# Updated rows kept on chip, normed rows stored turned, experts in steps of four tiles, a packed count

### What is the reference?

```python
x = x + _L0_gnn_ref(_layernorm(x), src, dst, edge_weight, W, b)            # 12500 nodes, 256 wide
x = x + _L0_ffn_ref(_layernorm(x), ...)                                    # 8 experts, capacity 1954 rows
x = x + _L1_gnn_ref(_layernorm(x), edge_index, edge_weight, 12500, ...)    # sums, batch norm, relu
x = x + _L1_ffn_ref(_layernorm(x), ...)                                    # attention over 131072 edges gives
                                                                           # scores; 2 of 4 experts are mixed
def _L1_ffn forward(x, edge_index, ...):
    h = (x_flat @ W_gat).reshape(M, HEADS, NUM_EXPERTS)
    e = leaky_relu(a_src[src] + a_dst[dst])
    ...                                        # softmax over the edges of each node, scores, top 2, w
    for ei in range(NUM_EXPERTS):
        g = jnp.where(topk_i == ei, w, 0.0).sum(-1)
        hh = gelu(x @ W1[ei] + b1[ei])         # 256 -> 512
        out = out + g[..., None] * (hh @ W2[ei] + b2[ei])
```

### What was edited?

- `run_experts`: in the fourth block of each expert the first matmuls and the relu cover 417 slots (what is left of the capacity of 1953) in place of 512; the load of the second offsets goes ahead of the weights, and TensorE waits for their split form only before the first result.
- `normalize_nodes`: the new rows replace the sums on chip; only the last 28 tiles are stored to HBM. The normed rows are stored in turned form, in pieces of four tiles, from the tiles that the attention weights are multiplied with.
- `attend`: loads turned rows by four tiles, so no transposes and no copies of them; hidden layers in 100 steps over 512 columns (two of the old steps at once; the last four over 256), results still by two tiles (196). The one-hot tiles are made from bf16 inputs, innermost six fields together, in two instructions of 128x768 in place of one of 128x1536 with an f32 input; the counting matmul has its operands the other way round, with 98 columns streamed, both operands strided by six elements. The bases of the counts are found by two matmuls without a last transpose. Buffers are placed in the part of the sums' memory that is free.
- `mix_experts`: results are loaded by two tiles into seven buffers (before: by seven tiles into three); the rows are mixed in place, and only the 28 stored tiles are loaded.

```diff
+QUAD = 4
+QUADS = -(-TILES // QUAD)
+KEEP = 10 * GROUP
@@ run_experts
+    slots_of = lambda g: min(W, CAP - g % BLOCKS * W)
                     if g == 0:
+                        sp.dma_start(b2_all[:, :, :], b2.unsqueeze(0).to_broadcast([3, EXPERTS, D])).then_inc(b2_in, 16)
                         load_weights(0)
-                        sp.dma_start(b2_all[:, :, :], b2.unsqueeze(0).to_broadcast([3, EXPERTS, D])).then_inc(b2_in, 16)
-                pe.wait_ge(b2_done, 1)
-                            ins = nc.tensor.matmul(hid_ps[h % HB][:, :], w1s[n][:, c, fc * P:(fc + 1) * P], xt[g % 2][:, c, :], start=c == 0, stop=c == 1)
+                            ins = nc.tensor.matmul(hid_ps[h % HB][:, 0:wide], w1s[n][:, c, fc * P:(fc + 1) * P], xt[g % 2][:, c, 0:wide], start=c == 0, stop=c == 1)
+                        if m == 0:
+                            pe.wait_ge(b2_done, 1)
@@ normalize_nodes
-                    sp.dma_start(xn[g, :, :, :], x[g % B][:, :, :]).then_inc(x_stored[g % B], 16)
+                    if g * GROUP >= KEEP:
+                        sp.dma_start(xl[g - KEEP // GROUP, :, :, :], group(g)).then_inc(x_stored, 16)
-                    sp.wait_ge(normed, (g + 1) * GROUP)
-                    sp.dma_start(fn[g, :, :, :], f[g % 2][:, :, :]).then_inc(f_stored[g % 2], 16)
+                            sp.wait_ge(copied, end)
+                            sp.dma_start(f_turned[q, :, :, 0:(end - q * QUAD) * P], xt[q % 2][:, :, 0:(end - q * QUAD) * P]).then_inc(f_stored[q % 2], 16)
-                    link(nc.vector.scalar_tensor_tensor(xg, part[g % 2][:, :, :], 0.0, xg, ALU.max, ALU.add))
+                    link(nc.vector.scalar_tensor_tensor(group(g), part[g % 2][:, :, :], 0.0, x[g % B][:, :, :], ALU.max, ALU.add))
@@ attend
-        hot = s.sb("hot", [P, 2, COLS, 2, P], BF16)
+        hot = s.sb("hot", [P, 4, P, COLS], BF16)
+        places = spare[:, 24 * D:24 * D + P * COLS // 2].bitcast(BF16).rearrange("p (n j) -> p n j", n=P)
-                        h = hot[:, g % 2, c % COLS, :, :]
-                        ins = nc.tensor.matmul(count_ps[0:TILES, 0:P], h[:, 0, 0:TILES], h[:, 1, :], start=c == 0, stop=c == GCH - 1)
+                        h, j = hot[:, g % 2 * 2 + c % COLS // 3, :, :], 2 * (c % 3)
+                        ins = nc.tensor.matmul(count_ps[:, 0:TILES], h[:, :, j + 1], h[:, 0:TILES, j], start=c == 0, stop=c == GCH - 1)
-                            ins = nc.tensor.transpose(ft_ps[:, d, q * P:(q + 1) * P], x[k2 % 3][:, q, d * P:(d + 1) * P], k.ident[:, :])
-                                ins = nc.tensor.matmul(hid_ps[m % 3][:, c, :], w1[:, e, d, fc * P:(fc + 1) * P], ft[k2 % 2][:, d, :], start=d == 0, stop=d == 1)
+                            ins = nc.tensor.matmul(hid_ps[m % HB][:, 0:cols_n], w1[:, e, d, fc * P:(fc + 1) * P], ft[n // GEXP % 2][:, d, 0:cols_n], start=d == 0, stop=d == 1)
-                    nc.scalar.activation(ft[k2 % 2][:, :, :], ft_ps[:, :, :], ACT.Copy).then_inc(copied, 1)
+                link(v.tensor_copy(places[:, :, :], bc(k.iota[:, :], COLS)))
-                        v.tensor_tensor(hot[:, n % 2, 0:c, :, :], bc(bc(k.iota[:, :], 2, 1), c, 1), bc(fields[:, at:at + c, :], P, 3),
-                                        ALU.is_equal).then_inc(hot_done, 1)
+                        for at in cols(n)[::3]:
+                            c = min(3, GCH - at)
+                            ins = v.tensor_tensor(hot[:, n % 2 * 2 + at % COLS // 3, :, 0:2 * c], places[:, :, 0:2 * c],
+                                                  bc(fields[:, at:at + c, :].rearrange("p c d -> p (c d)"), P, 1), ALU.is_equal)
+                        ins.then_inc(hot_done, 1)
@@ mix_experts
-        made = [s.sb(f"made{n}", [P, GROUP, E * D], F32) for n in range(YB)]
+        made = [s.sb(f"made{n}", [P, 2, E * D], F32) for n in range(YB)]
-                    nc.tensor.matmul(out, k.ident[:, :], rows[g % XB][:, j, :], start=True, stop=False)
+                    nc.tensor.matmul(out, k.ident[:, :], x[:, t, :], start=True, stop=False)
```

More of the change, by code:

```diff
@@ L1445, in normalize_nodes @@
         f = [s.sb(f"f{b}", [P, GROUP, D], F32) for b in range(2)]
-        xt = [s.sb(f"xt{b}", [P, 2, P], F32) for b in range(2)]
+        xt = [s.sb(f"xt{b}", [P, 2, QUAD * P], F32) for b in range(2)]
         stats, mv = s.sb("stats", [P, GROUP, 6], F32), s.sb("mv", [P, 2, GROUP, 2], F32)
@@ L1451, in normalize_nodes @@
         out_ps = [s.ps(f"out_ps{b}", [P, 512]) for b in range(2)]
-        loaded, x_stored = ([s.sem(f"{n}{b}") for b in range(B)] for n in ("loaded", "x_stored"))
+        loaded, x_stored = [s.sem(f"loaded{b}") for b in range(B)], s.sem("x_stored")
         f_stored = [s.sem(f"f_stored{b}") for b in range(2)]
@@ L1657, in _, with attend @@
                 link(nc.vector.tensor_copy(fields[:, :, 1], wide[:, :]))
-def attend(nc, k, a, table, words, src, dst, fields, res, last_i, f, ys):
+def attend(nc, k, a, table, words, src, dst, fields, res, last_i, f_turned, ys, spare, hid):
     W, S, B = HEADS * GEXP, HEADS * GEXP + HEADS, GWIDE
     FAR = -1e30
[L1671 to L1674, removed]
+    FC, HB = GHID // P, 4
+    STEPS, HALVES, PIECES = -(-TILES // QUAD) * GEXP, TILES // 2 * GEXP, 4
+    pairs_of = lambda n: range(2 * (n // GEXP), min(2 * (n // GEXP) + 2, TILES // 2))
+    half_at = lambda n: 2 * n if n <= STEPS - GEXP else 2 * (STEPS - GEXP) + n - (STEPS - GEXP)
+    halves = [(n, k2, h) for n in range(STEPS) for h, k2 in enumerate(pairs_of(n))]
+    assert len(halves) == HALVES and all(halves[half_at(n)][0] == n for n in range(STEPS))
+    wide = lambda n: 2 * P * len(pairs_of(n))
+    due = lambda b: HALVES * (b + 1) // GBLOCKS + 1
     yv = ys.rearrange("(k q p) (e d) -> k e p q d", q=2, p=P, e=GEXP)
     with Stage(nc) as s:
-        flag, start = s.sb("flag", [P, GREC], I32), s.sb("start", [P, GREC], F32)
-        cont, far = s.sb("cont", [P, GBLOCKS, B + 1], F32), s.sb("far", [P, GBLOCKS, B + 1], F32)
-        led = s.sb("led", [P, GREC], F32)
+        y_all = s.sb("y_all", [P, 3, 2, D], F32)
+        y = [y_all[:, n, :, :] for n in range(3)]
+        flag = hid[1][:, :, :].rearrange("p c t -> p (c t)")[:, 0:GREC].bitcast(I32)
+        led = y_all[:, :, :, :].rearrange("p n q d -> p (n q d)")[:, 0:GREC]
+        start = s.sb("start", [P, GREC], F32)
+        cont, far = s.sb("cont", [P, GBLOCKS, B + 1], F32), s.sb("far", [P, B + 1], F32)
         first, none, has, fix, away, spot = (s.sb(n, [P, 1], F32) for n in ("first", "none", "has", "fix", "away", "spot"))
         fix_i, spot_i = s.sb("fix_i", [P, 1], I32), s.sb("spot_i", [P, 1], I32)
-        ends, base = s.sb("ends", [P, P], F32), s.sb("base", [P, 1], F32)
+        ends = s.sb("ends", [P, TILES], F32)
         begun = s.sb("begun", [P, GROWS], F32)
@@ L1717, in attend @@
         spared = s.sem("spared")
-        own, chain, freed, shifted, exped, made, run, based, ended, turned, tail_done, tail_turned, tail_exp, tail_exped, joined_done, carried, row_in, row_exp, row_exped, row_done, row_out = (
-            s.sem(n) for n in ("own", "chain", "freed", "shifted", "exped", "made", "run", "based", "ended", "turned", "tail_done", "tail_turned", "tail_exp",
+        own, chain, freed, shifted, exped, made, run, based, tail_done, tail_turned, tail_exp, tail_exped, joined_done, carried, row_in, row_exp, row_exped, row_done, row_out = (
+            s.sem(n) for n in ("own", "chain", "freed", "shifted", "exped", "made", "run", "based", "tail_done", "tail_turned", "tail_exp",
                                "tail_exped", "joined_done", "carried", "row_in", "row_exp", "row_exped", "row_done", "row_out"))
@@ L1761, in _ @@
                 load(1)
-                for n in range(STEPS):
-                    if n % GEXP == 0 and n // GEXP + 2 < TILES // 2:
-                        load(n // GEXP + 2)
+                for m, (n, k2, h) in enumerate(halves):
+                    if h == 0 and n % GEXP == 0 and 2 <= n // GEXP + 1 < QUADS:
+                        load(n // GEXP + 1)
                     for b in range(GBLOCKS):
-                        if due(b) + PIECES - 1 == n:
+                        if due(b) + PIECES - 1 == m:
                             store_block(b)
-                    sp.wait_ge(y_taken, n + 1)
-                    sp.dma_start(yv[n // GEXP, n % GEXP, :, :, :], y[n % 3][:, :, :]).then_inc(y_out[n % 3], 16)
+                    sp.wait_ge(y_taken, m + 1)
+                    sp.dma_start(yv[k2, n % GEXP, :, :, :], y[m % 3]).then_inc(y_out[m % 3], 16)
                 for b in range(GBLOCKS):
-                    if due(b) + PIECES - 1 >= STEPS:
+                    if due(b) + PIECES - 1 >= HALVES:
                         store_block(b)
@@ L1775, in _ @@
                 for n in range(3):
-                    sp.wait_ge(y_out[n], len(range(n, STEPS, 3)) * 16)
+                    sp.wait_ge(y_out[n], len(range(n, HALVES, 3)) * 16)
             @block.tensor
@@ L1796, in hidden @@
```

(113 more changed lines are left out.)

146 lines of the change are left out of this document (61 added, 85 removed).

### What did one profiled run look like?

How to read it: one execution, slowest core, us unless ns; L and a number is a source line. 1 busy time by engine, 2 the same in 40 slices (tenths; PEclk the granted TensorE clock), 3 DMA queues, 4 the chain that set the end, 5 groups by cost and what they waited for, 6 DMA issues and landing times. The chain is left out here.

```text
span 8308.0 us, 93765 instructions
## 1 busy us (share of the span) xinstructions
PE 5608.3 (68%) x21790; PEld 4404.8 (53%) x21790; DVE 4724.5 (57%) x8956; ACT 3743.3 (45%) x9836; POOL 5122.6 (62%) x4772
## 2 busy tenths in 40 slices
PE   5555555555567999944455555555566999999957
PEld 4344444444454666633344444444455888777846
DVE  6455555655677999937544444444566544444334
ACT  3566666666541222213366666666632322222224
POOL 4777777777732222233477777777744777777761
PEclk9777777777758999977677777777775999999978
DMA  5334434333331111134333333333336222222247
GB/s 149 107 112 114 114 114 114 109 102 101 97 106 55 54 51 41 46 87 155 107 102 103 103 103 104 103 103 104 100 87 174 62 60 57 55 59 56 63 136 267
DMA packets 537128, 817.36 MB, mean 98 GB/s; under 512 B 123182, under 2 KB 407963, under 8 KB 536507
## 3 DMA queue, kind: packets, MB, share of 16 engines
q0 software_dynamic: 200736, 454.79, 20.8%
q1 hardware_dynamic: 335872, 356.58, 13.4%
HBM read 606.08 MB, written 206.47 MB: 98 GB/s over the span
## 5 line engine op out<-in xcount | busy, mean ns | idle before, releaser
L825 PE MATMUL part<-rows,spread 128*128 x6656 | 2285.0, 518 | 1763.8 <-SPq L765 1562.7
L825 PEld LDWEIGHTS part<-rows,spread 128*128 128x128 f32 x6656 | 1755.2, 270 | 2291.1 <-issue 1926.7
L804 DVE TENSOR_TENSOR agg<-agg,part 128x256 f32 x3328 | 1403.1, 422 | 1887.4 <-PE part L825 1555.7
L787 POOL DMA_INDIRECT rows<-f,row x1568 | 1571.8, 1002 | 515.3 <-issue 477.7
L787 POOL DMA_INDIRECT rows<-h,row x1568 | 1536.5, 980 | 506.5 <-issue 477.7
L844 ACT ACTIVATE spread<-iota,place 128x128 f32<-128x128 f32 x3328 | 1016.9, 388 | 1547.6 <-PE part L825 1450.3
L1731 POOL DMA_INDIRECT rows<-gat,src x1122 | 1260.8, 1124 | 342.1 <-issue 342.1
L850 ACT ACTIVATE spread<-spread,weight 128x128 f32<-128x128 f32 x3328 | 1017.3, 388 | 13.7
L1806 PE MATMUL hid_ps<-ft,w 128*128 128x256 f32 x3136 | 740.1, 389 | 66.2 <-ACT hid L1863 50.1
L1816 PE MATMUL y_ps<-w,hid 128*128 128x256 f32 x3136 | 716.2, 382 | 0.0
L397 POOL COPY spare<-pay 128x1024 f32<-128x1024 f32 x105 | 222.5, 2119 | 762.3 <-DVE pay L384 505.7
(11 more groups left out here) (386 smaller groups left out, 6189.7 us busy)
## 6 DMA issues: line engine op xcount, KB each, us to landing
x<-x SPq DMA_DIRECT2D x56, 896.0 KB, 9.0
expert_rows<-y SPq DMA_DIRECT2D x196, 256.0 KB, 2.3
made<-expert_rows SPq DMA_DIRECT2D x14, 3584.0 KB, 17.5
rows<-f,row POOLq DMA_INDIRECT x1568, 2.8
rows<-h,row POOLq DMA_INDIRECT x1568, 2.8
rows<-gat,src POOLq DMA_INDIRECT x1122, 2.4
xbuf<-zero SPq DMA_DIRECT2D x128, 128.0 KB
x<-xbuf SPq DMA_DIRECT2D x32, 512.0 KB, 4.9
```

The costliest lines, as they stand in the source:

```text
L787: pool.indirect_dma_start(out=rows[:, u, :], out_offset=None, in_=table, in_offset=bass.IndirectOffsetOnAxis(ap=q.row[:, c:c + 1], axis=0) ...
L804: nc.vector.tensor_tensor(sum_t, sum_t, part[:, p % NB, 0:D], ALU.add).then_inc(added, 1)
L825: nc.tensor.matmul(part[:, p % NB, 0:D], spread[:, p % (2 * BANKS), :], row_p, start=True, stop=True).then_inc(multiplied, 1)
```

### How long did it take before?

| | us |
|---|---|
| time before, median of 3 runs (8285.89 to 8293.02) | 8292.18 |
| the profiled execution's own time | 8310.17 |
| its span | 8308.0 |
| TensorE busy in the span | 5608.3 (68%) |
| VectorE busy | 4724.5 (57%) |
| ScalarE busy | 3743.3 (45%) |
| GpSimd busy | 5122.6 (62%) |
| HBM read / written, MB | 606.08 / 206.47 |

### What did the forecast say?

It took the attention stage as bound by two chains, with GpSimd's gathers ending it, and the first experts as bound by TensorE. 8292 - 120 - 36 - 5 - 4 = 8127 us, range 8070 to 8210.

### Did it help?

New time over old: 0.9855, so faster.

The changed kernel takes 8169.51 us (8164.11 to 8178.54, 4 runs) against 8291.06 us (8285.89 to 8293.02, 4 runs): ratio 0.9855, 95% interval [0.9838, 0.9873], 121.5 us faster.

| us | before | after | difference |
|---|---|---|---|
| up to the first experts' first matmul | 2557.9 | 2536.2 | -21.7 |
| from there to `normalize_nodes` | 3518.9 | 3503.1 | -15.8 |
| `normalize_nodes` | 276.0 | 275.2 | -0.8 |
| table | 25.7 | 25.7 | 0.0 |
| `attend` | 1636.6 | 1544.3 | -92.3 |

What follows compares the result with a forecast made beforehand.

Steps and rivals of the forecast that it cites:

- main cause: Attention stage: the 1.75 us one-hot instruction stalls GpSimd's gathers, about 1.1 us in each of 171 steps, 185 us in all.
- GpSimd's gain: Attention stage: packed bf16 halves cut the stall to about 0.4 us a step; gathers end near 7860, 120 us earlier.
- The step that failed: Attention stage: TensorE ends 120 to 150 us earlier, near 7830, so the gathers' -120 us stands.
- Hidden matmuls: Attention stage, TensorE: 1568 matmuls in 512-column form, 437 ns against 236 ns for 256 columns, save 55 us.
- Leaving transposes: Attention stage, TensorE: forty-nine turns of 0.60 us leave, 30 us.
- Counting: Attention stage, TensorE: fewer counted columns help it end earlier; no separate size given.
- prediction's way to a slower kernel: Attention stage: strided operands lengthen 1024 counting matmuls and weight loads by 0.2 us each; about 8315 us; slower 0.03.
- Waits: Attention stage, TensorE: part of the 50 us wait for ScalarE goes.
- First experts: Stage bound by TensorE: 256 matmuls lose 95 of 512 columns, 21 us; most of the 19.7 us offsets wait goes: -36 us.
- Normalizing and mixing: Normalizing stage: stores leave, but VectorE hardly waits for them, -5 us; mixing stage: gate stops stay, fewer bytes give 4 us.

### Why was the prediction right in its time and wrong in part of its account?

**The main cause holds.** 92.3 of the profiled 131.2 us come from the attention stage, and there from the one-hot instruction. Before, one VectorE instruction of 1757 ns in each of 171 steps stalled GpSimd's 1,122 indirect table loads, whose mean span was 1124 ns; the last load ended the stage. The rows of the kernel before show how:
```profile
6926.53 0.94 POOL L1731 DMA_INDIRECT rows<-gat,src  x1 [0.31 <-issue]
6926.68 1.76 DVE L1963 TENSOR_TENSOR hot<-iota,fields 128x1536 bf16<-128x1536 f32 x1
6927.78 1.48 POOL L1731 DMA_INDIRECT rows<-gat,src  x1 [0.30 <-issue]
...
6930.64 1.76 DVE L1963 TENSOR_TENSOR hot<-iota,fields 128x1536 bf16<-128x1536 f32 x1
6930.82 2.40 POOL L1731 DMA_INDIRECT rows<-gat,src  x1 [0.30 <-issue]
```
The load that began 0.15 us before the instruction took its usual 0.94 us; the two that began under it ended 0.82 us after its end. So did, within 0.01 us, nine in ten of the 178 loads that began so between 6400 and 7790 us, and nine in ten of the loads that met no one-hot instruction took 0.94 to 0.96 us. Two packed bf16 instructions of 555 ns bring the loads' mean span to 975 ns. With the old one-hot tiles (one instruction, f32 input, contiguous columns for TensorE) put back into the changed kernel and all else left, it took 8268.9 us, 0.39% under the kernel before instead of 1.45%, and the stage 1633.5 us, as long as before within 3.1 us.

**GpSimd's gain was sized too low.** The table loads were expected to end 120 us earlier in the stage, from a stall of 0.4 us a step. They end 140 us earlier (1464 us after its begin instead of 1604): the stall is 0.18 us, since a load that begins under one of two short instructions is held only to the end of that one. With both joined into one of 961 ns the stall was 0.41 us, the prediction's figure. Of GpSimd's gain TensorE took back some: with the counting made cheaper (contiguous columns streamed) the last table load starts 169 us earlier than before (1434 us after the stage's begin instead of 1603). In the changed kernel GpSimd waited 30.4 us for buffers that VectorE frees, and VectorE for TensorE's results.

**The step that failed: TensorE would end 120 to 150 us earlier and so not cap the gain.** It ended 75 us earlier (its last expert matmul starts 1510 us after the stage's begin instead of 1585), 46 us behind the table loads, and set the end. That is why the stage gave 92 and not 120 us or more. The terms:

- Hidden matmuls, expected -55 us. They were priced at 236 ns for 256 columns against 437 ns for 512, busy time over count. The 236 ns came from a stage in which TensorE had waits and a clock of 0.98, and held the pipelined tail of each group of 16; with the packed tiles and count alone put into the kernel before, the same matmuls took 227 ns. The 437 ns came from another stage, with almost no waits. In one timeline of the kernel after the two forms stand side by side, each with the group that follows it:
```profile
7801.86 7.03 PE L1808 MATMUL hid_ps<-agg,w 128*128 128x512 f32 x16
...
7808.72 7.07 PE L1819 MATMUL y_ps<-agg,hid 128*128 128x256 f32 x32
...
7815.63 3.62 PE L1808 MATMUL hid_ps<-agg,w 128*128 128x256 f32 x16
...
7819.08 3.19 PE L1819 MATMUL y_ps<-agg,hid 128*128 128x256 f32 x14
```
  From start to the next group's start the wide form takes 6.86 us and the narrow one 3.45 us, 6.90 us twice: 0.04 us saved in four tiles and an expert, 4 us in 96 such. By spans (7.03 against twice 3.62) it would seem 0.2 us, 20 us in all, but the tails overlap the next group.
- Leaving transposes, expected -30 us. Steps of four tiles and turned rows together shortened TensorE's time from stage begin to its last expert matmul by 24 us (1534 us in the kernel before with the packed tiles and count alone, 1510 us in the changed one), so some 20 us are the transposes'.
- Counting, expected a little cheaper. It cost 78 us more (86.5 to 164.5 us busy), for the streamed operand has a step of six elements. This was the prediction's way to a slower kernel, at 0.2 us a matmul; it came true with 0.076 us, and the sum had nothing for it. With contiguous columns streamed in the changed kernel, which makes the counts wrong but keeps their number, the counting took 75.4 us and the whole kernel 8099.0 us, ratio 0.9759 to before.
- Waits, expected to yield part of 50 us. TensorE stood still for 85.2 us in its 1394 us window before, and for none in the window after; and with the packed tiles and count alone, where TensorE had no waits and a clock of 1.00, the two-tile experts were busy 34.9 us less. The rows of before show what a wait costs beyond itself:
```profile
6928.87 1.95 PE L1806 MATMUL hid_ps<-ft,w 128*128 128x256 f32 x8
6933.22 3.43 PE L1806 MATMUL hid_ps<-ft,w 128*128 128x256 f32 x8 [2.41 <-ACT hid L1863]
```
```profile
6934.00:6935.00 1.00, 1.00 (x4) 0.82 (x3) 0.85 (x2) 0.63 (x2) 1.00 (x1) 0.50 0.83 269
```
  Eight matmuls took 1.95 us before a stop of 2.41 us (and one of 2.08 us at 6926.4) and 3.43 us behind it, while the granted clock was 0.50, the 1.2 GHz level. Waits and clock together paid for the counting.

On TensorE, then, removing the stall was worth more than removing work: with the packed tiles and count alone, and 78 us of counting added, it ended 51 us earlier in the stage. The prediction gave at most 50 us for what came to 120, and nothing for what cost 78; that the time still lies in its range is partly luck.

**Why the one-hot instruction holds a load, and why it got faster.** The Trainium skill, "SBUF — State Buffer", section "Who interferes with whom", says that a VectorE instruction with two SBUF inputs contends with a GpSimd instruction that reads SBUF, but infers that `tensor_tensor` spares descriptor generation. The trace fits the first, if fetching a table load's row numbers is such a read, and not the second: loads that began under the 1.76 us `tensor_tensor` took 1.48 and 2.40 us instead of 0.94 us. That it is this port was not shown by any run. The Trainium skill, "VectorE: DVE Perf Modes", section "What auto-detection actually checks", says that `tensor_tensor` runs at double pace if every tensor is 16-bit with step one; here 1536 elements took 1757 ns with an f32 input and one operand repeating its innermost element, and 961 ns all in bf16 with steps of one innermost, which agrees. Which of the two conditions the old form paid for was not tried.

**First experts, expected -36 us: right.** TensorE's wait ahead of the stage fell by 16.0 us (expected most of 19.7), and from its first hidden to its last result matmul the stage shortened by 17.4 us (1048.0 to 1030.6) against the 21 us priced for narrower matmuls: 33 us in all. The narrow form has 418 columns in the trace and not 417, for the capacity is 1954.

**Normalizing and mixing, expected -5 and -4 us: -0.8 and -0.6 us.** Fewer bytes are no time where nobody waits for them. In the mixing stage TensorE's seven stops for the gate tiles stayed, 81.2 us before and 90.2 us after:
```profile
PE sum_ps L2088 <- ACT diag L2108: 90.2, 7, 26.1
```

The total, 8169.5 against a predicted 8127 us, is late by 42 us: 28 in the attention stage, 8 in the normalizing and mixing stages; the rest is no more than the scatter between executions, as the profiled pair differs by 131.2 us and the medians by 121.5.

### What carries over to other kernels?

Where two engines' chains end a stage within 20 us of each other, price both after the change, with every new operand's step, before taking the smaller gain; here the layout that took VectorE's one-hot tiles from 299 to 175 us cost TensorE 78 us. A pace for comparison has to come from stretches of like clock and like grouping, best from start to start of whole groups in one timeline. And where loads issued by GpSimd are held to the end of a VectorE instruction that they begin under, short instructions cost them less than one long one of the same work: 0.18 against 0.41 us a step here.

### What did the runs show of the hardware that was not expected?

- A bf16 matmul of 98 streamed columns had a span of 310 ns with a step of six elements (12 bytes) in the streamed operand, and 210 ns contiguous; six of them in a row about 0.96 us against 0.44 us (164.5 and 75.4 us over 171 steps). The same step in the loaded operand made a load of 128 columns 129 ns long instead of 101 ns, which did not show in the matmuls' time (75.4 against 76.8 us).
- A table load that began under a VectorE one-hot instruction ended 0.81 to 0.83 us after that instruction's end, whether the instruction was 1.76 or 0.96 us long; one that had begun 0.15 us ahead of it took its usual 0.94 us. That this goes by an input port and not by something else that such instructions share was not tried.
- With short waits spread over a stage, 85 us in 1394, the granted clock was 0.98 in the mean, and 6272 expert matmuls were busy 34.9 us longer than without them. Behind a stop of 2.41 us the clock stood at 0.50 for about three us of full work, and eight matmuls took 3.43 instead of 1.95 us.
